# Layer 1 of a two-layer transformer as one stream by token blocks: projection chains between attention steps

## The chip, the cores and the metric

The kernel runs on the 8 cores of one Trainium2 chip. Each core computes one of 8 sequences by itself (2048 tokens, width 1024); all cores run the same program and exchange nothing. The metric is the device time of the slowest core in microseconds. Engines are TensorE (PE, matmuls into PSUM), VectorE (DVE), ScalarE (ACT), GpSimd (POOL) and SyncE (SP), which issues DMAs, as GpSimd does too.

## What is computed

Layer 0 (a linear attention with its MLP, and a gated FFN with fp4 rounding) is not touched. Layer 1, the part that changes, is this, for every sequence `x` of 2048 rows:

```python
qkv = x @ attn_W + attn_b                      # 16 heads of 64
scores = einsum('bhki,bhqi->bhkq', k, q) / 8   # masked: key <= query
prob = softmax(scores, over keys)
out = (prob applied to v) @ out_W + out_b
x = layernorm(x + out)                         # x3
x_prev = x shifted by one token, first row 0
xr = mu_r * x + (1 - mu_r) * x_prev;  xk = mu_k * x + (1 - mu_k) * x_prev
r = sigmoid(xr @ W_r.T);  k = square(relu(xk @ W_k.T))
y = layernorm(x + r * (k @ W_v.T))
```

## The kernel before

The program is written by hand: one instruction list per engine, with semaphores between them, so the order in the code is the order on each engine. Tokens come in 16 tiles of 128 rows (`TT`) and four blocks of 512 (`QC`, `CW`). Data and weights are float16, sums float32 in PSUM. PSUM is four pairs of two banks (`PSW`), one bank holds 512 columns.

Layer 0 ends with a loop over the 16 token tiles. For each, TensorE runs six chunks of gate and up matmuls (`gates`, L425) and then the down projection of the tile before (`downs`, L439), whose transposed input comes through one buffer by three DMA transposes (L1327). SyncE issues these only after the down projection before has read the buffer. The gate and up weights lie in `BIG` by chunk.

Layer 1 has four stages, and at three places all engines wait for all others (`begin`, L223). **Q, K, V**: GpSimd loads the Q and K weights (L1238) when the last up projection of the FFN has run, the V weights after the last sum, and the output weights after the last V tile. SyncE transposes the 16 tiles of `x` (L1265). TensorE runs 64 chains of eight matmuls for Q and K (L452) and 16 V tiles of 16 matmuls and two for the bias; VectorE writes all of them to SBUF (L1031 to L1045). **Attention**: `STEPS` (L199) lists 320 steps, head pair outermost, then query block, then key tile; a unit is one head pair and one query block, 4, 8, 12 or 16 steps long, 32 units in all. A step n has `scores` (L476; two matmuls for two heads, K of 64 rows, one bank each, two pairs in turn), an exponential by ScalarE (L686), for the last four steps of a unit a mask by GpSimd (L1249), and `values` (L487; two matmuls of V and two of ones for the sums of the softmax, 64 columns wide). TensorE issues `scores(n + 2)`, then `values(n)`. The last four steps of a unit have 512, 384, 256 and 128 columns. The accumulators alternate between two pairs; at a unit's end VectorE takes the reciprocal of the sums (L1056) and multiplies. **Output projection**: 16 tiles of 16 matmuls, two for the residual by an identity matrix and two for the bias; VectorE's statistics (L773), ScalarE's square root (L559) and normalization (L695), SyncE's transposes of the result, while GpSimd loads 24 pieces of weight for mixing. **Mixing**: by token block, 8 chains for k (relu L708, square L1093) with 4 tiles of r between them (sigmoid L714), then 4 output tiles (L1107, L1110, statistics, L782, store). VectorE makes the mixed inputs of a block (`mixes`, L1066: 16 pairs of L1076 and L1079) after the squares of the block before and ahead of its output tiles.

## Time and profile before

| | |
|---|---|
| median of 3 runs | 2296.99 us (2295.75 to 2298.06) |
| profiled execution | 2307.75 us |
| its span, slowest core (5) | 2306.2 us |
| spans of the 8 cores | 2281.9 to 2306.2 us |
| mean granted TensorE clock | 0.952 to 0.959 |
| busy: TensorE, VectorE, ScalarE, GpSimd | 2006, 1339, 782, 407 us |
| layer 0 to the last FFN chunk | to about 1475 us |
| Q, K, V with the last down projection | 1507 to 1698 us |
| attention | 1698 to 1998 us |
| output projection | 1998 to 2085 us |
| mixing | 2085 to 2306 us |

Times are of one profiled execution on its slowest core. A matmul is pipelined: it shows 379 ns from start to end, and the next one starts after 213 ns, so the pitch between starts is what it costs. The busy share of TensorE tells only that something was in it. The shapes behind an instruction tell which part of the array it uses: 128*128 is all of it, 64*128 two row halves, 128*64 two column halves; two matmuls on the two halves run together and stand in one row as x2.

### The profile page before, as it was taken

The page shows a single profiled execution, that of the slowest core. Times are in us where ns is not written, and L with a number is a line of the kernel's source. Part 1 is how long each engine was busy: PE and PEld are TensorE (multiplying, and loading weights), DVE is VectorE, ACT ScalarE, POOL GpSimd, SP SyncE. Part 2 cuts the span into 40 slices and gives each one's busy share as a digit, 9 for nine tenths or more (in the row PEclk, how much of TensorE's full clock was granted, in tenths as well). Part 3 has the DMA queues.
Part 4 walks back from the last instruction along what each step waited for, and adds up shares of the span by engine and source line. Part 5 has one row for each costly group of instructions (what it writes and reads, how often), then busy time and mean ns, then how long its engine had stood idle before and what let it go on. Part 6 is the DMA issues. An engine that isn't in the chain of part 4 may idle for free.

```text
span 2306.2 us, 29777 instructions; the slowest of 8 cores (2281.9 to 2306.2 us)
## 1 busy us (share of the span) xinstructions
PE 2006.0 (87%) x10108; PEld 849.4 (37%) x10108; DVE 1339.1 (58%) x2249; ACT 782.0 (34%) x1107; POOL 406.9 (18%) x553
## 2 busy tenths in 40 slices
PE   5998897698999997679999999789988989898877
PEld 2333343343444443234444444334322222233333
DVE  2767656355636464088888888634334443456665
ACT  1563433551515141012211221100048988623222
POOL 5222243033332423000000000100023232400000
PEclk9999999899999998889999999889999999999899
DMA  9993489469272729962121222490020000281001
GB/s 152 164 175 71 91 153 187 78 138 255 87 238 64 235 71 187 207 123 44 35 44 32 44 44 44 76 182 1 1 37 1 1 1 1 37 157 27 37 37 73
DMA packets 283252, 209.33 MB, mean 91 GB/s; under 512 B 224608, under 2 KB 228960, under 8 KB 282592
## 3 DMA queue, kind: packets, MB, share of 16 engines
q1 hardware_dynamic: 241632, 104.63, 22.1%
q0 software_dynamic: 41472, 102.80, 21.9%
q8 instruction: 84, 1.38, 0.2%
q14 instruction: 64, 0.52, 0.1%
HBM read 174.36 MB, written 38.27 MB: 92 GB/s over the span
## 4 chain that ended last, share of the span: by engine, by line
PE 48%; DVE 18%; ACT 9%; DMA 7%; issue 7%; SPq 7%; POOL 3%; DVEq 1%; ACTq 0%; POOLq 0%
PE ps L287 36%; ACT BIG L686 7%; PE ps L407 7%; SPq L1290 4%; DVE BST L773 3%; SPq L1265 2%; DMA BIG<-BIG 2%; DVE BIG L1079 2%; DMA ROT<-w_gate 2%; PE ps L498 1%; DMA BIG<-w2scr 1%; DVE QSC L968 1%; DVE QG L960 1%; PE ps L291 1%; PE ps L481 1%
## 5 line engine op out<-in xcount | busy, mean ns | idle before, releaser
L287 PE MATMUL ps<-BIG 128*128 128x512 f16 x5568 | 1248.4, 384 | 170.9 <-DVE ROT L1107 31.6
L287 PEld LDWEIGHTS ps<-BIG 128*128 128x128 f16 x5568 | 541.6, 99 | 855.8 <-issue 269.3
L407 PE MATMUL ps<-BIG 128*128 128x512 f16 x1024 | 239.4, 395 | 49.5 <-DMA BIG<-w2scr 43.9
L686 ACT ACTIVATE BIG<-ps 128x1024 f16<-128x1024 f32 (+1 forms) x320 | 259.4, 935 | 36.9 <-PE ps L481 36.8
L1056 DVE RECIPROCAL XST<-ps 128x512 f32<-128x512 f32 x32 | 107.5, 3358 | 170.9 <-PE ps L501 170.2
L287 PE MATMUL ps<-BIG,KVN 128*128 128x512 f16 (+1 forms) x768 | 162.5, 372 | 22.6 <-DVE bct L1018 21.6
L407 PEld LDWEIGHTS ps<-BIG 128*128 128x128 f16 x1024 | 101.2, 101 | 185.5 <-issue 79.5
L498 PE MATMUL ps<-BIG 128*64 128x512 f16 (+3 forms) x640 | 120.7, 371 | 21.0 <-POOL BIG L1249 19.9
L649 ACT ACTIVATE BIG<-ps,consts_f_s 128x512 f16<-128x512 f32 x128 | 86.9, 685 | 147.5 <-PE ps L287 146.9
L773 DVE BATCH_NORM_STATS2 BST<-ps 128x6 f32<-128x512 f32 x128 | 82.9, 690 | 79.3 <-PE ps L291 75.3
L481 PE MATMUL ps<-BIG 64*128 64x512 f16 (+3 forms) x640 | 115.7, 353 | 13.4 <-ACT BIG L686 11.3
L1147 POOL TENSOR_TENSOR bct<-bct,QG 128x1024 f16<-128x1024 f16 (+1 forms) x57 | 107.8, 1892 | 102.5 <-DVE bct L758 102.1
L1249 POOL TENSOR_TENSOR BIG<-BIG,consts_b_s 128x256 f16<-128x256 f16 x128 | 84.1, 669 | 209.9 <-ACT BIG L686 208.8
L287 PEld LDWEIGHTS ps<-BIG,KVN 128*128 128x128 f16 x768 | 75.7, 100 | 110.0 <-issue 38.9
L501 PE MATMUL ps<-BIG 128*64 128x512 f16 (+3 forms) x640 | 114.9, 350 | 0.0
L559 ACT ACTIVATE BST<-BST,EPSC 128x1 f32<-128x1 f32 x96 | 28.1, 293 | 197.7 <-DVE BST L794 115.6
L1155 POOL DMA_DIRECT2D BIG<-awq x8 | 4.3, 576 | 493.1 <-PE ps L287 493.1
L481 PEld LDWEIGHTS ps<-BIG 64*128 64x128 f16 x640 | 36.4, 93 | 130.4 <-issue 130.4
L996 DVE SCALAR_TENSOR_TENSOR BIG<-BIG,ps 128x512 f16<-128x512 f16 x32 | 19.5, 681 | 103.0 <-PE ps L421 103.0
L559 ACT ACT_TABLE_LOAD x22 | 28.2, 1283 | 135.5 <-DVE BST L775 135.5
L498 PEld LDWEIGHTS ps<-BIG 128*64 128x64 f16 x640 | 37.2, 106 | 87.2 <-issue 85.0
L672 ACT ACTIVATE XST<-ps 128x512 f16<-128x512 f32 x32 | 19.1, 597 | 147.9 <-PE ps L287 147.8
(185 smaller groups left out, 1966.8 us busy)
## 6 DMA issues: line engine op xcount, KB each, us to landing
BIG<-w2scr SPq DMA_DIRECT2D x128, 256.0 KB, 5.7
wgoA<-bct POOLq DMA_DIRECT2D x33, 256.0 KB, 4.7
w2scr<-W POOLq DMA_DIRECT2D x32, 256.0 KB, 8.7
BIG<-W POOLq DMA_DIRECT2D x32, 256.0 KB, 33.1
y<-BIG SPq DMA_DIRECT2D x16, 512.0 KB, 2.7
XST<-w_gate POOLq DMA_DIRECT2D x12, 512.0 KB, 11.2
BIG<-xT POOLq DMA_DIRECT2D x32, 128.0 KB, 21.9
ROT<-w_gate POOLq DMA_DIRECT2D x8, 512.0 KB, 12.2
```

The lines of the kernel that those rows point to most:

```text
L287: last = h.matmul(bank, lhs[j], rhs[j][b], start=(j == 0), stop=(j == n - 1 and extra is None))
L407: last = h.matmul(DB[j][half], blk(G3, k2, 512, j * 128, j * 128 + 128), blk(WAB, k2 % 8, 1024, half * 512, half * 512 + 512), start=(k2 = ...
L481: last = h.matmul(PSW[n % 2][:, hd * 512 + q0:hd * 512 + 512], blk(G2, t, T, kt * 128, kt * 128 + 128, hd * 64, hd * 64 + 64), blk(G1, t, ...
L498: h.matmul(o[hd * 64:hd * 64 + 64, q0:512], vtile(kt)[:, t * 128 + hd * 64:t * 128 + hd * 64 + 64], prob(n)[:, hd, q0:512], start=(kt == 0 ...
L501: last = h.matmul(o[hd * 64:hd * 64 + 64, 512 + q0:1024], G3[:, 0:64], prob(n)[:, hd, q0:512], start=(kt == 0), stop=(kt == 4 * qc + 3))
L649: h.activation(blk(G3, k2, 512), PSW[0 if tc else 3][:, k2 % 2 * 512:k2 % 2 * 512 + 512], AF.Gelu, bias=cols["b1"][:, k2:k2 + 1]).then_inc ...
L686: h.activation(prob(n)[:, :, q0:512], PSW[n % 2][:, :].rearrange("p (h c) -> p h c", c=512)[:, :, q0:512], AF.Exp).then_inc(*ac.inc("attn" ...
L773: h.bn_stats(BST[:, b + 6 * i:b + 6 * i + 6], src[:, i * 512:i * 512 + 512]).then_inc(*dv.inc())
L1056: h.reciprocal(s, o[:, 512:1024]).then_inc(*dv.inc())
L1147: h.tensor_tensor(q, q, QG[:, scales_at(k):scales_at(k) + w // 16].unsqueeze(2).broadcast_to([128, w // 16, 16]), op=ALU.mult).then_inc(*p ...
L1249: h.tensor_tensor(p, p, cs["trimask"][:, :].unsqueeze(1).broadcast_to([128, 2, 128]), op=ALU.mult).then_inc(*pl.inc("attn", "mask", n))
L1290: h.dma_start_transpose(out=gate_up(c, up), in_=dram["wgoA"][r0:r0 + w, :]).then_inc(*ft_ld[c].inc("ffn"))
```

## The change

The three places where all engines wait are gone, and layer 1 becomes one list.

- **Order of attention**: query block outermost, then head pair. Steps and units are otherwise the same 320 and 32.
- **Chains** (`FLOW`): one chain is eight matmuls of 512 columns for one head pair of Q or K of a block, or for half the width of a V tile or of an output tile. The 24 chains of block 0 run before attention, 8 of them (Q) ahead of the last FFN down projection. Blocks 1 to 3 (72 chains) and the output tiles 0 to 11 (24 chains) are cut in halves of four matmuls, which stand between `scores(n + 2)` and `values(n)` of fixed steps (`PLACE`): three chains per unit in query blocks 0 and 1, four in block 2, two in block 3. ScalarE writes Q, K and V out of PSUM; the V bias is added to attention's output instead of by matmuls. VectorE adds the residual to output tiles 0 to 11.
- **PSUM**: scores keep two pairs, chains take the two banks of the last, and values have one pair where they had two. VectorE therefore copies the sums and multiplies and adds the V bias first (`free`), and takes the reciprocal afterwards.
- **Weights** go into FFN chunks as these fall free: Q, K, V after the up chunks 0, 1 and 2 of the last tile, output weights after block 1's chains, weights for mixing at the first three units of block 3. The transposes of `x` block 0 are issued between the second and third hidden transpose of the last FFN tile.
- **x3** of tiles 0 to 11 is stored to DRAM, and read back by block, transposed and as rows. The standard deviation in layer 1 after the FFN comes from GpSimd by a power of -0.5, no longer from ScalarE's square root.
- **Mixing**: the mixes of block 0 stand in VectorE's list two per unit of query block 3, those of the later blocks between the squares, and the last four output tiles between the r tiles of mixing's first block.

The core of the diff (buffers, semaphores, constants and host arrays left out):

```diff
...
+        AWQ, AWK, AWV = BIG[:, 32768:40960], BIG[:, 40960:49152], BIG[:, 49152:57344]
+        OUTW = BIG[:, 57344:65536]
+        WR, WK, WV = AWQ, AWK, AWV
+        PROB, ONES = BIG[:, 69632:73728], BIG[:, 73728:73792]
+
+        def x2t(qc):
+
+            b = (57344, 61440, 0, 4096)[qc]
+            return BIG[:, b:b + 4096]
...
+        STEPS = [(t, qc, kt, max(0, kt * 128 - qc * CW)) for qc in range(QC) for t in range(NH // 2)
                  for kt in range(4 * (qc + 1))]
+        LAST = len(STEPS) - 1
+
+        def unit_end(u):
+
+            qc, t = divmod(u, 8)
+            return STEPS.index((t, qc, 4 * qc + 3, 384))
+
+        def q_chains(qc):
+            return [("q", qc, t) for t in range(8)]
+
+        def k_chains(qc):
+            return [("k", qc, t) for t in range(8)]
+
+        def v_chains(qc):
+            return [("v", qc * 4 + j, c) for j in range(4) for c in range(2)]
+
+        FLOW = q_chains(0) + k_chains(0) + v_chains(0)
+        PLACE = {}
+        for u in range(32):
+            qc, t = divmod(u, 8)
+            if qc < 2:
+                own = (q_chains(qc + 1) + k_chains(qc + 1) + v_chains(qc + 1))[3 * t:3 * t + 3]
+            elif qc == 2 and t < 4:
+                own = k_chains(3)[2 * t:2 * t + 2] + [("o", t, 0), ("o", t, 1)]
+            elif qc == 2:
+                own = (q_chains(3) + v_chains(3))[4 * t - 16:4 * t - 12]
+            else:
+                own = [("o", 4 + t, 0), ("o", 4 + t, 1)]
+            n0, steps = STEPS.index((t, qc, 0, 0)), 4 * (qc + 1)
+            for m in range(2 * len(own)):
+                at = 0 if m < 2 else 1 + (m - 2) * (steps - 1) // (2 * len(own) - 2)
+                PLACE.setdefault(n0 + at, []).append((len(FLOW) + m // 2, m % 2))
+            FLOW += own
+        CHAIN = {key: i for i, key in enumerate(FLOW)}
+        FILLED = [CHAIN["v", 4 * qc + 7, 1] for qc in range(QC - 1)] + [len(FLOW) - 1]
...
+            def flow(i, half):
+
+                kind, a, b = FLOW[i]
+                bank = PSW[3][:, i % 2 * 512:i % 2 * 512 + 512]
+                if half == 0:
+                    if i >= 2 and FLOW[i - 2][0] == "o":
+                        e.wait_ge(dv.at("flow", "sum", *FLOW[i - 2][1:]))
+                    elif i >= 2:
+                        e.wait_ge(ac.at("flow", i - 2))
+                    if kind == "o":
+                        e.wait_ge(w_ld.at("oproj"))
+                        e.wait_ge(row_l0["outb"].at("all"))
+                        e.wait_ge(dv.at("attn", "out", a // 4 * 8 + 7))
+                    else:
+                        e.wait_ge(l0_ld["aw" + kind].at("all"))
+                        e.wait_ge(x2_tr[a // 4 if kind == "v" else a].at("all"))
+                for ft in range(4 * half, 4 * half + 4):
+                    if kind == "q":
+                        last = h.matmul(bank, blk(AWQ, ft, 1024, b * 128, b * 128 + 128), blk(x2t(a), ft, CW),
+                                        start=(ft == 0), stop=(ft == 7))
+                    elif kind == "k":
+                        last = h.matmul(bank, blk(AWK, ft, 1024, b * 128, b * 128 + 128), blk(x2t(a), ft, CW),
+                                        start=(ft == 0), stop=(ft == 7))
+                    elif kind == "v":
+                        last = h.matmul(bank, blk(x2t(a // 4), ft, CW, a % 4 * 128, a % 4 * 128 + 128),
+                                        blk(AWV, ft, 1024, b * 512, b * 512 + 512), start=(ft == 0), stop=(ft == 7))
+                    else:
+                        last = h.matmul(bank, blk(q_block(a // 4), ft, CW, a % 4 * 128, a % 4 * 128 + 128),
+                                        blk(OUTW, ft, 1024, b * 512, b * 512 + 512), start=(ft == 0), stop=False)
+                if half:
+                    if kind == "o":
+                        last = h.matmul(bank, ones[0:1, 0:128], BR[0:1, 1056 + b * 512:1568 + b * 512],
+                                        start=False, stop=True)
+                    last.then_inc(*mm.inc("flow", i))
+            for i in range(8):
+                flow(i, 0)
+                flow(i, 1)
...
             downs(TT - 1)
-
-            e.wait_ge(l0_ld["awqk"].at("all"))
-            for i in range(64):
-                qk, qc, t = i // 32, i // 8 % 4, i % 8
-                if i < 4:
-                    e.wait_ge(ac.at("ffn", "silu", 95))
-                    e.wait_ge(dv.at("ffn", "h", 95))
-                else:
-                    e.wait_ge(dv.at("qkv", "qk", i - 4))
-                e.wait_ge(x2_tr[qc].at("all"))
-                chain([PS[i % 4][:, :]],
-                      [blk(QKW, 8 * qk + ft, 1024, t * 128, t * 128 + 128) for ft in range(FT)],
-                      [[blk(G4, ft, T, qc * CW, qc * CW + CW)] for ft in range(FT)]
-                      ).then_inc(*mm.inc("qkv", "qk", i))
-            e.wait_ge(l0_ld["awv"].at("all"))
-            e.wait_ge(row_l0["abv"].at("all"))
-            for tt in range(TT):
-                b = (tt % 2) * 2
-                e.wait_ge(dv.at("qkv", "qk", 63) if tt < 2 else dv.at("qkv", "v", tt - 2))
-                chain([PS[b][:, :], PS[b + 1][:, :]],
-                      [blk(G4, ft, T, tt * 128, tt * 128 + 128) for ft in range(FT)],
-                      [[blk(WAB, ft, 1024, 0, 512), blk(WAB, ft, 1024, 512, 1024)] for ft in range(FT)],
-                      (ones[0:1, 0:128], [BR[0:1, 0:512], BR[0:1, 512:1024]])).then_inc(*mm.inc("qkv", "v", tt))
-            ends("qkv")
-            begin(e, "attn")
+            for i in range(8, 24):
+                flow(i, 0)
+                flow(i, 1)
...
+                e.wait_ge(ac.at("attn", "p", n - 2) if n >= 2 else ac.at("ffn", "silu", 95))
+                if n < 2:
+                    e.wait_ge(dv.at("ffn", "h", 95))
+                e.wait_ge(ac.at("flow", CHAIN["q", qc, t]))
+                e.wait_ge(ac.at("flow", CHAIN["k", kt // 4, t]))
...
+                e.wait_ge(ac.at("flow", CHAIN["v", kt, t // 4]))
+                if kt == 0:
+                    e.wait_ge(dv.at("attn", "free", u - 1) if u else dv.at("ffn", "sum", TT - 1))
+                o = PSW[2]
...
+            for n in range(LAST + 1):
+                if n + 2 <= LAST:
                     scores(n + 2)
+                for i, half in PLACE.get(n, ()):
+                    flow(i, half)
                 values(n)
...
+            def projection(tt):
+
+                pair = PSW[2 + tt % 2]
+                if tt == 12:
+                    e.wait_ge(dv.at("attn", "free", 31))
+                elif tt == 13:
+                    e.wait_ge(dv.at("flow", "sum", 11, 1))
+                else:
+                    e.wait_ge(ac.at("oproj", "ln", tt - 2))
+                e.wait_ge(dv.at("attn", "out", 31))
+                e.wait_ge(x2_ld[tt % 4].at("oproj", tt))
...
+                        if qc == 0:
+                            projection(12 + j)
...
+            for i in range(8):
+                evicted(i)
...
             deviation("ffn", TT - 2)
+            for i in range(8, 13):
+                evicted(i)
...
                              AF.Exp).then_inc(*ac.inc("attn", "p", n))
-            ends("attn")
-            begin(e, "oproj")
-
+                for i, half in PLACE.get(n - 1, ()):
+                    if half and FLOW[i][0] != "o":
+                        evicted(i)
...
+            for u in range(32):
+                qc, t = divmod(u, 8)
+                tile = t if qc == 2 and t < 4 else 4 + t if qc == 3 else None
+                if tile is not None:
+                    for c in range(2):
+                        i = CHAIN["o", tile, c]
+                        e.wait_ge(mm.at("flow", i))
+                        e.wait_ge(x2_ld[tile % 4].at("oproj", tile))
+                        after()
+                        h.tensor_tensor(SUM[:, c * 512:c * 512 + 512], PSW[3][:, i % 2 * 512:i % 2 * 512 + 512],
+                                        X2[tile % 4][:, c * 512:c * 512 + 512], op=ALU.add
+                                        ).then_inc(*dv.inc("flow", "sum", tile, c))
+                    variance_of("flow", tile, SUM)
+                if qc == 3:
+                    mixes(0, 2 * t, 2 * t + 2)
+                o, q = PSW[2], blk(q_block(qc), t, CW)
+                e.wait_ge(mm.at("attn", "v", unit_end(u)))
+                after()
+                h.tensor_copy(XST[:, 0:512], o[:, 512:1024]).then_inc(*dv.inc())
+                after()
+                h.scalar_tensor_tensor(XST[:, 512:1024], XST[:, 0:512], cols["abv"][:, t:t + 1], o[:, 0:512],
+                                       op0=ALU.mult, op1=ALU.add).then_inc(*dv.inc("attn", "free", u))
+                if tile is not None:
+                    if tile >= 2:
+                        e.wait_ge(x3_st[tile % 2].at(tile - 2))
+                    by_deviation("flow", tile, SUM, rot(tile % 2))
+                after()
+                h.reciprocal(XST[:, 0:512], XST[:, 0:512]).then_inc(*dv.inc())
+                after()
+                h.tensor_tensor(q, XST[:, 512:1024], XST[:, 0:512], op=ALU.mult).then_inc(*dv.inc("attn", "out", u))
...
+                    if qc == 0 and i % 2:
+                        j = i // 2
+                        if j:
+                            shift_of(11 + j)
+                        e.wait_ge(mm.at("oproj", 12 + j))
+                        variance_of("oproj", 12 + j, PSW[2 + j % 2])
+                    if qc == 0 and i >= 4:
+                        mixes(1, i * 4 - 16, i * 4 - 12)
+                    elif 0 < qc < 3:
+                        mixes(qc + 1, i * 2, i * 2 + 2)
+                if qc == 0:
+                    shift_of(15)
...
+            for c, (name, buf) in enumerate((("awq", AWQ), ("awk", AWK), ("awv", AWV))):
+                e.wait_ge(mm.at("ffn", "u", 90 + c))
+                l0_weight(name, buf)
...
+            for u in range(32):
+                qc, t = divmod(u, 8)
+                if u == 8:
+                    e.wait_ge(mm.at("flow", FILLED[0]))
+                    weight(("oproj",), OUTW, "out_W")
+                if qc == 3 and t < 3:
+                    e.wait_ge(mm.at("flow", FILLED[2]))
+                    weight(("mix",), (WK, WR, WV)[t], ("W_k", "W_r", "W_v")[t])
+                for n in range(unit_end(u) - 3, unit_end(u) + 1):
+                    masked(n)
+                if qc == 2 and t < 4:
+                    rooted("flow", t)
+                elif qc == 3:
+                    rooted("flow", 4 + t)
...
+                    if tt == TT - 1 and j == 2:
+                        e.wait_ge(mm.at("ffn", "u", 93))
+                        for r in range(4):
+                            turned_block(x2t(0), r, blk(G2, r, D), x2_tr[0], "all")
...
+            for tt in range(4, 12):
+                if tt == 8:
+                    e.wait_ge(mm.at("ffn", "u", 94))
+                turned_block(x2t(tt // 4), tt % 4, blk(G2, tt, D), x2_tr[tt // 4], "all")
+            keep(TT - 2)
             keep(TT - 1)
-            turned(G4, TT - 1, blk(G2, TT - 1, D), x2_tr[QC - 1], "all")
+            for tt in range(12, 16):
+                turned_block(x2t(3), tt % 4, blk(G2, tt, D), x2_tr[3], "all")
...
+            for tt in range(12):
+                x2_tile(tt + 4)
+                e.wait_ge(dv.at("flow", "ln", tt))
+                h.dma_start(out=dram["x3scr"][tt * 128:(tt + 1) * 128, :], in_=rot(tt % 2)).then_inc(*x3_st[tt % 2].inc(tt))
+                if tt == 3:
+                    e.wait_ge(x3_st[0].at(2))
+                    e.wait_ge(x3_st[1].at(3))
+                    e.wait_ge(mm.at("flow", FILLED[1]))
+                    x3_block(0)
+            e.wait_ge(mm.at("attn", "v", LAST))
+            x3_block(1)
+            e.wait_ge(x3_st[0].at(10))
+            e.wait_ge(x3_st[1].at(11))
+            x3_block(2)
...
```

## Rows read from the trace of the kernel before

**Rows 1.** Busy time by stage: stretch, then PE, PEld, DVE, ACT, POOL, clock, DMA, GB/s.

```profile
1507.00:1698.00 191.00, 188.00 (x848) 80.44 (x848) 72.00 (x104) 0.29 (x1) 5.31 (x10) 0.99 0.25 46
1517.00:1628.30 111.30, 111.30 (x518) 50.47 (x516) 50.25 (x70) 0.29 (x1) 4.24 (x8) 1.00 0.31 63
1698.00:1998.00 300.00, 266.06 (x1918) 83.58 (x1916) 126.42 (x63) 260.70 (x321) 87.23 (x134) 0.98 0.05 8
1998.00:2085.00 87.00, 78.06 (x321) 30.03 (x322) 45.80 (x106) 21.06 (x28) 12.73 (x24) 0.92 0.80 135
2085.00:2306.00 221.00, 173.67 (x769) 76.16 (x768) 135.54 (x267) 53.24 (x77) 0.00 (x0) 0.90 0.12 43
```

**Rows 2.** TensorE's waits in layer 1: total us, times, longest us.

```profile
PE ps L287 <- DVE ROT L1107: 31.6, 3, 10.5
PE ps L287 <- DMA BIG<-BIG: 22.2, 1, 22.2
PE ps L498 <- POOL BIG L1249: 19.9, 33, 2.4
PE ps L481 <- ACT BIG L686: 11.3, 31, 2.4
```

**Rows 3.** TensorE's timeline in attention: start, us, line, out<-in, shape, count.

```profile
1735.39 0.39 PE L481 MATMUL ps<-BIG 64*128 64x512 f16 x2
1735.71 0.41 PE L498 MATMUL ps<-BIG 128*64 128x512 f16 x2
1735.95 0.38 PE L501 MATMUL ps<-BIG 128*64 128x512 f16 x2
1736.31 0.34 PE L481 MATMUL ps<-BIG 64*128 64x384 f16 x2
...
1738.25 0.41 PE L501 MATMUL ps<-BIG 128*64 128x512 f16 x2
1738.59 0.23 PE L481 MATMUL ps<-BIG 64*128 64x128 f16 x2
```

**Rows 4.** TensorE's timeline over V tiles; the wait before in brackets.

```profile
1630.46 3.61 PE L287 MATMUL ps<-BIG 128*128 128x512 f16 x16 [1.01 <-DVE BIG L1041]
...
1634.54 3.63 PE L287 MATMUL ps<-BIG 128*128 128x512 f16 x16
```

**Rows 5.** Timeline of all engines where layer 0 ends, 1436 to 1512 us.

```profile
1462.39 0.69 DVE L1018 TENSOR_TENSOR XST<-ps,XST 128x512 f16<-128x512 f32 x1
...
1485.37 7.18 SPq L1327 DMA_TRANSPOSE BIG<-XST  x2
...
1492.65 10.21 SPq L1327 DMA_TRANSPOSE BIG<-BIG  x1
...
1507.40 4.86 PE L287 MATMUL ps<-BIG 128*128 128x512 f16 x13 [22.17 <-DMA BIG<-BIG]
```

**Rows 6.** DMA queues from 1476 to 1512 us: packets, MB, share of 16 engines.

```profile
q0 software_dynamic: 2304, 4.20, 72.0%
```

**Rows 7.** Groups of instructions in mixing, 2085 to 2306 us: busy, mean ns, idle before.

```profile
L1079 DVE SCALAR_TENSOR_TENSOR BIG<-BIG,OMU 128x512 f16<-128x512 f16 x48 | 36.1, 752 | 5.0
...
L708 ACT ACTIVATE BIG<-ps 128x512 f16<-128x512 f32 x32 | 18.6, 594 | 17.0 <-PE ps L287 17.0
L1076 DVE TENSOR_SCALAR BIG<-BIG,consts_f_s 128x512 f16<-128x512 f16 x48 | 16.7, 348 | 0.3
...
L1093 DVE TENSOR_TENSOR BIG<-BIG 128x512 f16<-128x512 f16 x32 | 13.3, 424 | 61.5 <-ACT BIG L708 61.4
```

**Rows 8.** VectorE's timeline in the last mixing block.

```profile
2283.27 1.29 DVE L1107 TENSOR_TENSOR ROT<-ps,BIG 128x512 f16<-128x512 f32 x2 [5.86 <-PE ps L287]
...
2292.10 1.29 DVE L1107 TENSOR_TENSOR ROT<-ps,BIG 128x512 f16<-128x512 f32 x2
...
2297.03 1.29 DVE L1107 TENSOR_TENSOR ROT<-ps,BIG 128x512 f16<-128x512 f32 x2
```

**Rows 9.** Groups of instructions in attention, 1698 to 1998 us.

```profile
L1056 DVE RECIPROCAL XST<-ps 128x512 f32<-128x512 f32 x32 | 107.5, 3358 | 170.9 <-PE ps L501 170.2
```

More of the change, by code:

```diff
@@ L292, in chain @@
                 return last
-            def ends(stage):
-                h.drain().then_inc(*pe_end.inc(stage))
             for idx, (kind, n) in enumerate(RING):
@@ L551, in act_program @@
             e.wait_ge(const_ld.at("all"))
-            def ends(stage):
-                h.drain().then_inc(*ac_end.inc(stage))
             def deviation(stage, tt):
@@ L721, in dve_program @@
             e.wait_ge(const_ld.at("all"))
-            def ends(stage):
-                h.drain().then_inc(*dv_end.inc(stage))
             def after():
@@ L1258, in sp_program @@
+            for tt in range(12, 16):
+                rooted("oproj", tt)
+            for tt in range(TT):
+                rooted("mix", tt)
         def sp_program(h):
```

298 lines of the change are left out of this document (149 added, 149 removed).

## The prediction

> **What bounds the kernel now.** I read, in this order: the busy table by stage of layer 1, TensorE's waits, the DMA view and the queue's timeline where layer 0 ends, and then single attention steps. The change touches nothing before the last FFN tile of layer 0, so everything up to 1475 us stays. The stretch table [rows 1] gives what is left: Q, K and V with the last FFN down projection 191 us, attention 300 us, output projection 87 us, mixing 221 us. In the first TensorE works without a break at full clock. In attention ScalarE is busy 261 of 300 us and TensorE 266. In the projection the DMA engines are at 0.80 and TensorE loses 9 us. In mixing TensorE is busy 174 of 221 us. TensorE's waits [rows 2] name the holes: 31.6 us (3 times 10.5) for VectorE's multiply L1107 in mixing, 22.2 us for one transpose before the last down projection, 19.9 us for GpSimd's mask, 11.3 us for an exponential.
>
> The question of the case is whether attention, which looks bound by ScalarE, leaves TensorE room for chains. The single steps answer it [rows 3]. Scores start every 0.92 us (1735.39, 1736.31), but inside that: scores to values 0.32, values to ones 0.24, and ones to the next scores 0.34 (1738.25 to 1738.59) even where TensorE has fallen behind after a mask and no exponential holds it. So a full step costs TensorE about 0.88 us of its own (bounds 0.87 and 0.90), against 0.64 for three streams of 512 columns: 0.11 goes at scores to values and 0.13 at ones to scores, where the shape of the array changes between 64*128 and 128*64. The room is 0.04 us a step, not 0.27. TensorE is the second bound, right under ScalarE.
>
> **The change part by part.** One chain of eight 512-column matmuls costs 111.3/64 = 1.74 us (the 64 of Q and K, 1517.0 to 1628.3, [rows 1]). A bias pair adds 0.45: V tiles start every 4.08 us (1630.46, 1634.54, [rows 4]) where the 16 matmuls of a tile take 3.6 to the end of the last.
>
> (1) Start of layer 1. Weight loads now wait for single FFN chunks instead of the last one. The first up projection of the last tile is read by VectorE at 1462.4 [rows 5], so the loads start there and not at 1476. Their price: the software queue held 72.0% of 36 us for 16 loads, 1.62 us each [rows 6]; 24 loads need 39 us of all DMA engines, so they end near 1502 at the earliest. What TensorE needs first is the Q weight (8 loads, there by about 1476) and the transposes of x block 0. But SyncE puts these behind its wait for the down projection of tile 14 and behind two hidden transposes, and that point is 1485.4 [rows 5]. There two transposes held the queue 7.2 us and the third 10.2 us while loads ran. Four more now stand in the same queue beside the same loads. They get through when the loads drain, so I let TensorE start at 1507.4 as before; bounds: 1495 if transposes cost only the 3.6 us of the first two, 1515 if each costs 10. The order is then 8 Q chains 13.9, down projection of tile 15 9.5 (44 matmuls at 1.74/8), 8 K and 8 V chains 27.8: 51.2 us. Attention begins at 1507.4 + 51.2 + 1.4 = 1560, where it began at 1698. Vector and ScalarE have the evictions (0.6 us of every 1.74, [rows 7]) hidden; ScalarE now stands in evictions ahead of the square root of tile 14, and what waits for that (normalizing tiles 14 and 15, their store and transposes) is first read by query block 2's chains, over 100 us later.
>
> (2) Attention. TensorE's own time for today's steps: 224 full ones at 0.88 and 32 of each narrower kind (0.72, 0.56, 0.40) are 197 + 54 = 251 us; of today's 300 the other 49 are the waits of [rows 2] (31) and the pace of the exponentials. Added: 72 Q, K and V chains and 24 projection chains, 96 x 1.74 = 167 us, and 24 bias matmuls, 5 us. The halves form 152 groups (4, 5, 7 and 3 per unit of the four query blocks, 8 units each), each with one change of shape more than today. The trace shows no change between 128*128 and either small shape; nearest are the 0.11 and 0.13 above, and I take 0.11, 17 us. Bounds: 0, and 0.24 (both changes that are seen, on top of today's). ScalarE: 300 us at today's pace and 72 evictions of 0.59 [rows 7], 343 us: no longer the bound. Stalls for masks and exponentials shrink, as chains stand in front of most value steps; in block 3 the diagonal steps have no chain. I keep 18 of the 49 us (bounds 5 and 40). Each unit now frees the single accumulator by a copy and a multiply-add, 0.65 each from PSUM [rows 8] and 1.6 us with gaps, behind which TensorE's next values wait; it has one scores step and a whole chain, 2.1 us, in front. Where a projection tile's sum and statistics stand before the copy late in the unit (block 2, four units), about 1 us each shows: 4 us. Attention: 251 + 167 + 5 + 17 + 18 + 4 = 462 us, from 1560 to 2022. The reciprocal, 3.36 us [rows 9], now follows the release and is read by a projection much later. Store and reload of x3, the masks, the power on GpSimd and the loads for mixing (24 x 1.62 = 39 us within 110) lie beside this.
>
> The Trainium skill, TensorEngine Tiling (Array Packing), section Key Properties, says that changing the tiling mode drains TensorE. The trace agrees with 0.11 and 0.13 us at each change [rows 3]; the rule speaks against cutting chains into halves, and the sum would be 17 us lower without it.
>
> (3) Mixing with the last four projections. Today a block's 16 mixes (0.35 + 0.75 us with gaps, 1.12 together, 17.9 us; [rows 7]) sit between the squares and the first L1107, and TensorE waits 10.5 us for each of three blocks. Now they go between squares; for later blocks a first-column fix adds some 0.2 x 16. VectorE has 3.4 of squares + 17.9 + 3.4 = 24.7 us in a phase in which TensorE has 16 chain-equivalents, 27.8 us. But VectorE comes out of the output tiles late: a tile costs it 4.93 us (2292.10 to 2297.03, [rows 8]), four and their start 24 us, where TensorE needs 14. So the period is 24 + 24.7 - 2.6 = 46 us against 55.6 today ((221 - 26.5 of tail - 27.8 of first chains)/3, [rows 1, 8]): what is late next is the last square, behind VectorE's own tiles. First block: 27.8 + 4 x 4.1 = 44 us, then 5 us wait for the normalization of tile 15, which VectorE reaches behind four mixes. Ends from attention's end: first outputs at 44, next block's chains at 63, outputs at 93.5, 139.5 and 181 (TensorE again sets the last: 14 + 27.8), and the tail from there to the end, 26.5 us today (first L1107 at 2283.3 less a chain, to 2306.2), so 208 us.
>
> **How it adds up.** 2022 + 208 = 2230 us of span against 2306.2, 76 us less. The profiled execution took 2307.75 and the median of three runs is 2296.99; the difference is taken off the median: 2220.
>
> **The rivals.**
> A. The room is real: the 0.24 us a step is slack that TensorE uses once the work is there (for: it starts only when exponentials end in most rows; against: the 0.34 where nothing holds it). Then TensorE has 174 + 172 us and ScalarE 343, attention about 378 (the same 22 us of stalls, and 10 for steps in which one or the other sets the pace), and the time is 2220 - 84 = 2136.
> B. The single accumulator: VectorE gets to the copy late in all units, not four, as statistics, mixes and reciprocals queue there. 1 us in each of 32 units, 2250. For: it has over 11 us of work per unit in block 3; against: 17 us units.
> C. Slower: the change of shape. If going from a small shape to 128*128 and back costs not 0.11 but 0.7 us per group (a drain on both sides, a weight load that nothing hides), 152 x 0.59 = 90 us eat more than the whole gain: 2310. It decides from 0.61 us (76/152 + 0.11). For: the switch is paid 152 times; against: the two changes that are seen cost a fifth of that. This is what the rule of the Trainium skill named above would do if drains to the full array are dearer; no row here shows them.
> D. The front does not move: the transposes of block 0 come out of the queue later than I think, up to 1530. 2243.
>
> **Chances.** Forecast 0.64 (own range 2190 to 2255: groups from 0 to 0.24 us is -17 to +20, the stalls -13 to +22, the start -12 to +8), A 0.14, B 0.08, D 0.08, C 0.06. The range runs from 2155, halfway to A, to 2280, which holds B, D and the dear ends together, and leaves out A and C. This kernel's measurement tells 0.2% (4.6 us) from no change: faster 0.92, within 0.02, slower 0.06, all of it in C.
>
> **What the profile after would show.** Right: TensorE's first wait ends near 1507 on a transpose of x block 0; attention begins near 1560; TensorE above 95% busy in it with steps without a chain still at 0.88; units of some 8, 12, 18 and 17 us; TensorE's 10.5 us waits for L1107 gone and short ones for the last square in their place. Wrong: unit lengths near 14 us in blocks 2 and 3 (A), rows "waits for DVE XST" of a microsecond per unit (B), more than 0.3 us around each half chain (C), a granted clock that falls under the 0.98 of today's attention.

## The result: 2267.55 us, and the profile after

The changed kernel takes 2267.55 us (median of 10 runs; before, 2302.55 us over 10 runs in the same comparison). The ratio is 0.9844, 95% interval 0.9817 to 0.9871: 36 us less (30 to 42), where 77 less was forecast. Direction and range held, the size did not: less than half of the forecast gain is there. In some executions the cores of one die show a lower granted clock and a time some per cent longer; ratios leave these out, and two experiments below (the front with the transposes first, and the change without mixing's order) had too few others for a ratio.

The profiled execution took 2265.53 us with a span of 2264.0. From its page, the head and the first line:

```profile
span 2264.0 us, 29849 instructions; the slowest of 8 cores (2229.3 to 2264.0 us)
...
PE 1985.7 (88%) x10052; PEld 828.6 (37%) x10052; DVE 1354.0 (60%) x2291; ACT 813.9 (36%) x1151; POOL 434.6 (19%) x584
```

Busy time by stage, as in [rows 1]: from the first Q chain to the first scores, attention, and from the last values to the end:

```profile
1505.20:1558.70 53.50, 53.47 (x236) 23.61 (x236) 4.36 (x12) 16.94 (x26) 0.00 (x0) 0.95 0.45 90
1558.70:2042.70 484.00, 445.24 (x2709) 143.14 (x2709) 239.51 (x239) 310.14 (x394) 116.44 (x172) 1.00 0.17 33
2042.70:2264.00 221.30, 193.19 (x852) 84.19 (x852) 152.69 (x329) 41.49 (x53) 14.31 (x21) 0.93 0.23 68
```

And TensorE's waits from 1470 us on, against [rows 2]:

```profile
PE ps L515 <- DMA BIG<-BIG: 26.8, 1, 26.8
PE ps L547 <- ACT BIG L783: 22.1, 33, 2.7
PE ps L565 <- POOL BIG L1383: 9.3, 23, 0.7
PE ps L337 <- DVE BIG L1208: 7.7, 2, 4.2
PE ps L565 <- DVE XST L1194: 6.8, 5, 1.9
PE ps L337 <- ACT BIG L792: 5.6, 2, 3.5
```

The three waits of 10.5 us for VectorE's multiply are gone. The hole in front (L515) is still there, and waits for exponentials (L547 for L783) went from 11.3 to 22.1 us. Attention is 484 us, with TensorE busy in 445 of them and ScalarE in 310: its bound changed hands.

Where the time went is best read from four stretches, since layer 0, which nothing here touches, differs by up to 30 us between cores and executions, and the later stretches hardly at all. Means over the 8 cores, worked out from the first and last start of each kind of matmul and each core's span:

| us | before | forecast | after |
|---|---|---|---|
| hole ahead of the first matmul after the last FFN gates | 21.2 | 22.2 | 24.2 |
| from there to the first scores | 190.5 | 52.6 | 53.0 |
| first scores to last values | 298.8 | 462 | 483.2 |
| last values to end | 308.6 | 208 | 218.4 |
| sum | 819.1 | 744.8 | 778.8 |

40 us less by this table; 34 us of the forecast's gain are missing, 21 in attention, 10 after it, 2 at the front. (The 4 us between these 40 and the 36 of the ratio are not placed.)

### The profile page after: what moved, and what is told of

The parts are those of the page before. It is cut to its first block, busy times and chain, and to the rows that moved or that the text cites. A ratio compares the mean times of both kernels' runs of the same rounds, so it can differ in the third digit from the quotient of the medians.

```text
span 2264.0 us, 29849 instructions; the slowest of 8 cores (2229.3 to 2264.0 us)
## 1 busy us (share of the span) xinstructions
PE 1985.7 (88%) x10052; PEld 828.6 (37%) x10052; DVE 1354.0 (60%) x2291; ACT 813.9 (36%) x1151; POOL 434.6 (19%) x584
## 3 DMA queue, kind: packets, MB, share of 16 engines
q0 software_dynamic: 41440, 102.80, 22.1%
## 4 chain that ended last, share of the span: by engine, by line
PE 57%; DVE 17%; issue 7%; SPq 6%; ACT 5%; DMA 5%; POOL 2%; DVEq 1%; POOLq 0%; ACTq 0%
PE ps L337 31%; PE ps L454 7%; SPq L1437 4%; PE ps L547 3%; PE ps L565 3%; PE ps L515 3%; DVE BST L864 3%; PE ps L521 3%; PE ps L518 2%; ACT BIG L783 2%; PE ps L524 2%; PE ps L568 2%; DVE QSC L1061 2%; DVE QG L1053 2%; DMA BIG<-w2scr 1%
## 5 line engine op out<-in xcount | busy, mean ns | idle before, releaser
L337 PE MATMUL ps<-BIG 128*128 128x512 f16 x4608 | 1030.2, 383 | 113.6 <-ACT BIG L708 31.7
L337 PEld LDWEIGHTS ps<-BIG 128*128 128x128 f16 x4608 | 449.1, 99 | 674.2 <-issue 190.1
L783 ACT ACTIVATE BIG<-ps 128x1024 f16<-128x1024 f32 (+1 forms) x320 | 268.3, 900 | 75.0 <-PE ps L547 75.0
L454 PE MATMUL ps<-BIG 128*128 128x512 f16 x1024 | 236.6, 392 | 49.0 <-DMA BIG<-w2scr 43.5
L1383 POOL TENSOR_TENSOR BIG<-BIG,consts_b_s 128x256 f16<-128x256 f16 x128 | 92.2, 732 | 439.4 <-ACT BIG L783 438.6
L454 PEld LDWEIGHTS ps<-BIG 128*128 128x128 f16 x1024 | 100.8, 100 | 183.1 <-issue 76.3
L547 PE MATMUL ps<-BIG 64*128 64x512 f16 (+3 forms) x640 | 114.6, 353 | 22.5 <-ACT BIG L783 22.1
L1192 DVE COPY XST<-ps 128x512 f32<-128x512 f32 x32 | 22.1, 692 | 165.1 <-PE ps L568 164.6
L864 DVE BATCH_NORM_STATS2 BST<-ps 128x6 f32<-128x512 f32 x104 | 67.4, 690 | 73.7 <-PE ps L341 70.5
L1201 DVE RECIPROCAL XST<-XST 128x512 f32<-128x512 f32 x32 | 107.3, 3353 | 3.3
L515 PE MATMUL ps<-BIG 128*128 128x512 f16 x256 | 65.5, 398 | 26.8 <-DMA BIG<-BIG 26.8
L547 PEld LDWEIGHTS ps<-BIG 64*128 64x128 f16 x640 | 32.3, 92 | 135.8 <-issue 134.7
L565 PEld LDWEIGHTS ps<-BIG 128*64 128x64 f16 x640 | 35.9, 106 | 109.2 <-issue 108.1
## 6 DMA issues: line engine op xcount, KB each, us to landing
BIG<-xT POOLq DMA_DIRECT2D x32, 128.0 KB, 22.1
```

Source lines behind the costliest of these rows:

```text
L337: last = h.matmul(bank, lhs[j], rhs[j][b], start=(j == 0), stop=(j == n - 1 and extra is None))
L454: last = h.matmul(DB[j][half], blk(G3, k2, 512, j * 128, j * 128 + 128), blk(WAB, k2 % 8, 1024, half * 512, half * 512 + 512), start=(k2 = ...
L515: last = h.matmul(bank, blk(AWQ, ft, 1024, b * 128, b * 128 + 128), blk(x2t(a), ft, CW), start=(ft == 0), stop=(ft == 7))
L547: last = h.matmul(PSW[n % 2][:, hd * 512 + q0:hd * 512 + 512], blk(k_block(kt // 4), t, CW, kt % 4 * 128, kt % 4 * 128 + 128, hd * 64, hd ...
L565: h.matmul(o[hd * 64:hd * 64 + 64, q0:512], vtile(kt)[:, t * 128 + hd * 64:t * 128 + hd * 64 + 64], prob(n)[:, hd, q0:512], start=(kt == 0 ...
L783: h.activation(prob(n)[:, :, q0:512], PSW[n % 2][:, :].rearrange("p (h c) -> p h c", c=512)[:, :, q0:512], AF.Exp).then_inc(*ac.inc("attn" ...
```

## Experiments

Every kernel ran beside the kernel before. What a part does is read from its own stretch, where an effect of 2 us is plain; whole times are given with their ratio to the kernel before. Theory T says that the missing 21 us are waits made by the order of the lists; its rival U, that TensorE's work sets the length and waits only move. Attention is counted here to the last values, 483.2 us in the changed kernel; the expectations of the next three experiments count it to the last scores, 480.5 us on most cores.

**Evictions one exponential later.** ScalarE's list had each eviction right behind the exponential of the next step. (Where `EVICT` is filled is left out; the comments tell its rule.)

```diff
-                for i, half in PLACE.get(n - 1, ()):
-                    if half and FLOW[i][0] != "o":
-                        evicted(i)
+                for i in EVICT.get(n, ()):   # n = chain's last step + 2, or + 1
+                    evicted(i)               # if its bank is needed within 3 steps
```

> The eviction of a chain by ScalarE stands one exponential later (behind the exponential two steps after the chain's second half) wherever the bank is not needed within three steps. Theory T (list order): in the changed kernel ScalarE stands idle in front of an eviction whose chain TensorE has not ended (1.35 us at 1666.9) while the next scores are already in PSUM, and TensorE's 22.1 us of waits for exponentials come from that. Then these waits fall to under 8 us and attention goes from 480.5 us (the same on six cores) to 465 to 470. Rival U (TensorE's own work sets the length, the waits are only where its slack shows): waits move to other places, attention stays at 478 to 481. Total: T about 0.6% below the changed kernel, U the same.

What it is about, in the timeline of the changed kernel (start, length, engine, line; idle before in brackets):

```profile
1665.48 0.39 PE L547 MATMUL ps<-BIG 64*128 64x512 f16 x2
...
1665.81 1.04 PE L518 MATMUL ps<-BIG 128*128 128x512 f16 x4
...
1666.94 0.69 ACT L764 ACTIVATE BIG<-ps,consts_f_s 128x512 f16<-128x512 f32 x1 [1.35 <-PE ps L518]
...
1667.53 1.93 ACT L783 ACTIVATE BIG<-ps 128x1024 f16<-128x1024 f32 x2
...
1668.68 0.39 PE L547 MATMUL ps<-BIG 64*128 64x512 f16 x2 [0.95 <-ACT BIG L783]
```

The scores of 1665.48 are done before 1665.9, but ScalarE stands in front of the eviction of the chain that TensorE starts only behind them. It evicts at 1666.94, exponentiates at 1667.53, and TensorE then waits 0.95 us for the exponential. Measured: attention 462.4 us (461.0 to 464.2), 20.8 less, ratio 0.9749 (0.9644 to 0.9855). TensorE's waits in that kernel:

```profile
PE ps L571 <- POOL BIG L1388: 9.3, 23, 0.7
...
PE ps L571 <- DVE XST L1199: 6.8, 5, 1.9
...
PE ps L553 <- ACT BIG L789: 2.7, 1, 2.7
```

22.1 us of waits became 2.7, the others didn't move. T holds and U falls; the gain is larger than T's own 10 to 15 us (to the last scores it is 460.1 us, where 465 to 470 was expected). Attention is now what the forecast had written, 462.

**Mixes at the unit's start** (block 3), the two lines `if qc == 3: mixes(0, 2 * t, 2 * t + 2)` moved ahead of the sums:

> In query block 3 VectorE makes its two mixes per unit at the unit's start and not right ahead of the diagonal steps. Theory T: the masks of block 3 take 0.91 us each and not 0.67 because VectorE's mixes run beside them, and TensorE waits 9.3 us for masks there; with the mixes elsewhere masks go back to 0.67, the waits for masks fall by 3 to 5 us and attention is 476 to 478 us. Rival (the masks are slow for another cause, for example the weight loads that GpSimd issues): masks stay at 0.9 us and attention at 480.5.

Attention 479.6 us, 3.6 less; ratio 0.9805 (0.9696 to 0.9913). GpSimd's masks in block 3, the changed kernel first, then this one (count, busy us, mean ns):

```profile
L1383 POOL TENSOR_TENSOR BIG<-BIG,consts_b_s 128x256 f16<-128x256 f16 x32 | 28.2, 907 | 106.7 <-ACT BIG L783 106.7
```

```profile
L1383 POOL TENSOR_TENSOR BIG<-BIG,consts_b_s 128x256 f16<-128x256 f16 x32 | 21.1, 669 | 111.6 <-ACT BIG L783 111.3
```

The same 32 masks on the same data take 0.91 us beside VectorE's mixes and 0.67 without, and the waits for masks in attention fell from 8.6 to 4.7 us, while those for exponentials rose from 22.1 to 24.1. This is as expected (477.9 us to the last scores, for 476 to 478).

**And the second chain on the diagonal**, `at = (0, 0, 12, 13)[m] if qc == 3 else ...` on top:

> As the kernel with the mixes first, and the second chain of each unit of query block 3 has its halves at steps 12 and 13 (were 1 and 8), in front of the first two masked value steps. Theory T: TensorE's mask waits in block 3 (9.3 us) are covered by chain matmuls that cost the same anywhere; attention falls by 5 to 8 us more than with the mixes alone, to 469 to 473. Rival: the sum of that chain and its statistics now reach VectorE late, the single accumulator is freed late, and what is won at the masks comes back as waits for the multiply-add L1194, so that attention is 476 or more.

Attention 477.0 us, 6.1 less than the changed kernel, and no mask wait left. To the last scores it is 475.0, between the theory's 469 to 473 and the rival's 476. From the last values to the end the time grew from 218.4 to 222.6, with a wait of 2.1 us for the last attention output, which stands behind the late sum in VectorE's list. In sum nearly 2 us worse than the mixes alone (ratio 0.9785, 0.9661 to 0.9909). The rival was right in kind and wrong in place: waits for the release stayed at 6.8 us, and what was won came back behind attention.

**Uncut chains**, on top of the later evictions:

```diff
-                at = 0 if m < 2 else 1 + (m - 2) * (steps - 1) // (2 * len(own) - 2)
+                at = m // 2 * steps // len(own)
```

> On top of the later evictions, chains are not cut: both halves stand in one step, spread evenly over the unit, so TensorE changes shape 96 times for them and not 152. If a group costs 0.11 us and nothing else, attention goes from 461 to 464 us down to 455 to 458. If going to the full array and back costs 0.6 us (the forecast's rival C, the drain), it falls by over 30 us. Rival: a whole chain of 1.74 us in one place leaves ScalarE without scores and the steps after it run at ScalarE's pace of 0.92 us, so that attention stays at 462 or grows.

Attention 458.2 us, at the upper end of what was expected and 4.2 less for 56 groups less: 0.075 us a group. Some waits for exponentials came back (8.7 us, was 2.7) and waits for the release fell (2.0, was 6.8); with these net 1.2 us counted it is 0.10. Ratio 0.9714 (0.9669 to 0.976). A dear change of shape is excluded. The changed kernel's own timeline has the price directly:

```profile
1932.38 0.39 PE L547 MATMUL ps<-BIG 64*128 64x512 f16 x2
1932.70 1.04 PE L524 MATMUL ps<-BIG 128*128 128x512 f16 x4
1933.66 0.41 PE L565 MATMUL ps<-BIG 128*64 128x512 f16 x2
...
1934.22 0.39 PE L547 MATMUL ps<-BIG 64*128 64x512 f16 x2
1934.54 0.41 PE L565 MATMUL ps<-BIG 128*64 128x512 f16 x2
...
1935.09 0.39 PE L547 MATMUL ps<-BIG 64*128 64x512 f16 x2
```

Scores to chain 0.32, as scores to values; four matmuls are 4 x 0.213 = 0.85, and the values start 0.96 later: 0.11 for the change from 128*128 to 128*64. A step without a chain is 0.87.

**Block 1's chains ahead of attention**, on top of the later evictions (24 more chains in front, none in block 0's units):

> On top of the later evictions, the 24 chains of block 1 run ahead of attention with those of block 0 and the units of query block 0 have none. This prices interleaving by itself. Theory T (TensorE's own work adds up, interleaving hides little): the stretch from the first Q chain to the first scores grows from 52.8 by 41.8 to 95 us; the units of query block 0 fall from 8.3 us to 4 to 5.5 (2.6 of steps, mask waits, and the release of the single accumulator, 1.6 us, now without a chain in front), so attention is 426 to 440 and the sum 6 to 19 us above the kernel with later evictions. Rival A of the forecast (attention has free room on TensorE): block 0's units keep nearly their length and the sum grows by over 30 us.

From first chain to first scores 94.5 us (41.7 more); attention 442.3 us, 20.1 less, a little over the expected 440. The sum is 21.5 us worse, just over the upper end of 19, ratio 0.9847 (0.9773 to 0.992). So about half of block 1's chains is hidden where they are interleaved, of which 12.5 us are not idle time of steps: TensorE's waits for the release of the single accumulator rose from 6.8 to 19.3 us, since no chain stands in front of the first values. The other 9 us were not looked into. Rival A (over 30) falls too.

**Front: V load held back**, one wait in GpSimd's list, `if c == 2: e.wait_ge(x2_tr[0].at("all"))`:

> The load of the V weights waits until x block 0 is transposed. Theory: the hole of 26.8 us on core 3 (21.0 on core 4) ahead of the first Q chain is the transposes of block 0 standing behind 24 weight loads; with 16 loads (26 us of DMA time from 1462) they end near 1490 and the first chain starts 8 to 12 us earlier, all of which stays in the total, since the V weights are first needed 37 us later. Rival (the transposes are slow by themselves or held by the down projection before): the hole stays within 3 us. A second rival: the V weights then come late and the same time is lost before V chain 16.

The hole fell from 24.2 to 12.5 us on average (10.3 to 14.3), ratio 0.9721 (0.9563 to 0.9879). This is the theory's 8 to 12. From first chain to first scores is 53.4 us (0.4 more), so V was not late.

**Front: transposes first, K and V loads behind them:**

> The changed kernel with the four transposes of x block 0 issued before the wait for the down projection of tile 14, and with the K and V weight loads waiting for them; the Q weights load as before. With the V load alone held back the hole before the first Q chain fell from 24.2 to 12.5 us (means of 8 cores). Theory (queue order and contention make the hole, in that order): it falls to 0 to 4 us, the hidden transposes of tile 15 then compete with the K and V loads and TensorE waits 0 to 8 us ahead of the last down projection: 12 to 22 us less in all, against the changed kernel. Rival: the transposes themselves are slow beside any load, and the same 12 us as with the V load are all there is.

The hole is gone, but TensorE waits 13.8 us (10.9 to 17.8) ahead of the last down projection, whose hidden transposes now meet the K and V loads; 0 to 8 us were expected there. Net 10.4 us, where the theory had 12 to 22: the rival was right, that no more is to be had than with the V load alone. It took 2254.47 us in its profiled execution; there is no ratio for it. In the changed kernel SyncE's queue shows what the loads do:

```profile
1478.55 6.01 SPq L1483 DMA_TRANSPOSE BIG<-XST  x2
1484.61 18.53 SPq L1472 DMA_TRANSPOSE BIG<-BIG  x4
1503.24 1.23 SPq L1483 DMA_TRANSPOSE BIG<-BIG  x1
1504.50 2.63 SPq L1472 DMA_TRANSPOSE BIG<-BIG  x2
```

Four transposes of 128x1024 hold the queue 18.5 us, most of it while the last of 24 loads run, and later ones 1.2 to 1.3 us each when the loads have ended.

**Squares on ScalarE:**

```diff
-                    h.tensor_tensor(k_act(i), k_act(i), k_act(i), op=ALU.mult).then_inc(...)
+                    h.activation(k_act(i), k_act(i), AF.Square).then_inc(*ac.inc("mix", "sq", n))
```

> The changed kernel with the squares of mixing made by ScalarE behind its relu instead of by VectorE. Theory: VectorE sets mixing's pace (7.7 us of TensorE's waits for the last square of a block); 3.4 us of squares less per block and the last square no longer behind two mixes bring the stretch from the last values to the end from 218.2 to 207 to 212 us. Rival: VectorE is not the bound, or ScalarE reloads its table for each square (1.28 us a load), and the stretch stays at 218 or grows.

From the last values to the end 208.8 us, 9.6 less; within the expected 207 to 212; all 7.7 us of waits for the last square are gone. Ratio 0.978 (0.9729 to 0.9832).

**One part of the change on the kernel before: mixes between squares.**

```diff
                     h.tensor_tensor(k_act(i), k_act(i), k_act(i), op=ALU.mult)...
-                if qc + 1 < QC:
-                    mixes(qc + 1, 0, 16)
+                    if qc + 1 < QC:
+                        mixes(qc + 1, i * 2, i * 2 + 2)
```

> The kernel before with one part of the change alone: the mixes of the next block between the squares, two after each (without the first-column fix, which that layout doesn't need). The three waits of 10.5 us for L1107 go. By the forecast's working VectorE's squares (3.4) and mixes (17.9) then follow its four output tiles and their start (24): a period of 24 + 21.3 - 2.2 = 43 us against 55.6, so mixing falls from 221 by 30 to 38 us, if this part stands by itself. Rival: the gain of mixing in the changed kernel came from the earlier mixes of block 0 and the stored x3, and here it is under 20 us.

2270.65 us, ratio 0.986 (0.9844 to 0.9877), 32 us less: two moved lines give nearly what the whole change gives, and the two intervals overlap. From the last values to the end 272.7 us, 35.9 less, within the expected 30 to 38. TensorE's timeline over the middle blocks:

```profile
2127.74 41.71 PE L287 MATMUL ps<-BIG 128*128 128x512 f16 x192 [1.34 <-ACT BIG L708]
2171.29 41.78 PE L287 MATMUL ps<-BIG 128*128 128x512 f16 x192 [1.83 <-ACT BIG L708]
```

and the same in the changed kernel:

```profile
2142.95 44.33 PE L337 MATMUL ps<-BIG 128*128 128x512 f16 x192 [3.55 <-DVE BIG L1208]
2191.46 57.79 PE L337 MATMUL ps<-BIG 128*128 128x512 f16 x256 [4.17 <-DVE BIG L1208]
```

A block takes 43.5 us (2127.74 to 2171.29) in the former and 48.5 in the latter (47.5 on core 4). The 192 matmuls themselves take 41.7 and 44.3.

**The change without that part**: in the changed kernel the 16 mixes stand again behind the last square.

> The changed kernel with one part undone: the mixes of the next block stand again between the last square and the output tiles, all 16 together. Theory (the change is two changes: the new order of mixing gives about 36 us, as on the kernel before by itself, and the stream of chains through attention gives about 4): from the last values to the end 245 to 256 us instead of 218.4, attention unchanged at 483, and the time within 0.4% of the kernel before, ratio 0.994 to 1.004. Rival (the stream is what gives the gain, and the order of mixing overlaps with it): at least half of the gain is kept, ratio below 0.992.

There is no ratio; the one execution to go by took 2290.26 us, beside 2297 to 2314 of the kernel before. On cores 0 to 3 the last values to the end take 249.2 us (expected 245 to 256) and attention 483.7, and the waits of mixing are back:

```profile
PE ps L337 <- DVE ROT L1232: 41.9, 3, 16.7
```

With the front of the changed kernel (24.2 and 53.0) the sum of the table above is 810 us: 9 less than before. The stream by itself gives about 9 us by this sum, and the order of mixing the other 31. The rival, that the stream keeps at least half of the gain, falls by the stretches; a ratio that would settle it is missing.

**All that helped, together**: later evictions, uncut chains, mixes at the unit's start, projection chains first in block 2's units, squares on ScalarE, the last normalization ahead of the mixes, and the third order of the front.

```diff
-                own = k_chains(3)[2 * t:2 * t + 2] + [("o", t, 0), ("o", t, 1)]
+                own = [("o", t, 0), ("o", t, 1)] + k_chains(3)[2 * t:2 * t + 2]
...
+                if tt == TT - 1:                     # SyncE, ahead of the wait for "d", tt - 1
+                    e.wait_ge(mm.at("ffn", "u", 93))
+                    for r in range(4):
+                        turned_block(x2t(0), r, blk(G2, r, D), x2_tr[0], "all")
...
+                if c == 2:                           # GpSimd, ahead of the V load
+                    e.wait_ge(hq_tr.at("ffn", TT - 1))
```

> All that helped, together: later evictions, uncut chains, the mixes of block 0 at the unit's start, in block 2 the projection chains ahead of the K chains of a unit (VectorE's sum and statistics then end before the accumulator's release), squares on ScalarE, the normalization of tile 15 ahead of the last mixes, and at the front the transposes of x block 0 ahead of the wait for tile 14, with only the V load held back until the hidden transposes of tile 15 have landed. Theory (the parts lie in different stretches and add): hole at the front 2 to 8 us (was 24.2) with under 4 us ahead of the last down projection; attention 450 to 455 (457.6 less 3 to 5 for masks and 1 to 2 for the release); last values to end 200 to 207. Sum against the changed kernel 55 to 65 us less, 2200 to 2212 us, ratio to the kernel before 0.955 to 0.963. Rival (waits move: what is taken away in one place is waited for in the next): at most half of it, over 2232.

2203.77 us (2197.41 to 2208.78), ratio to the kernel before 0.9566 (0.9545 to 0.9586): 98 us less than before, 64 less than the changed kernel. The stretches are 9.8, 53.4, 453.6 and 205.9 us, 56 less in sum than the changed kernel's. Core 4's windows and waits:

```profile
1546.90:1999.10 452.20, 436.38 (x2711) 146.88 (x2711) 233.48 (x239) 314.87 (x394) 107.92 (x172) 1.00 0.18 35
1999.10:2205.00 205.90, 186.63 (x852) 82.36 (x852) 141.54 (x297) 61.53 (x85) 14.48 (x21) 0.97 0.25 73
```

```profile
PE ps L553 <- ACT BIG L789: 10.8, 24, 2.7
PE ps L521 <- DMA BIG<-BIG: 10.4, 1, 10.4
PE ps L571 <- POOL BIG L1390: 4.7, 9, 0.5
PE ps L343 <- ACT BIG L797: 2.6, 1, 2.6
```

The parts add: attention is 29.6 us less, where later evictions, uncut chains and the earlier mixes gave 20.8, 4.2 and 3.6; the time after it 12.5 less, where the squares gave 9.6. The projection chains first and the earlier normalization were not tried by themselves. Only the hole in front is over its 2 to 8 us.

## The forecast, step by step

- **The front** held: 53.0 us from the first chain to the first scores for 52.6. The first chain's 1505.2 for 1507.4 is in part luck, as layer 0's gates ended at 1478.4 on this core and at 1485.2 on the one that the forecast was read from. The hole is 3 us longer than before on the mean of the cores, with eight more loads beside the transposes (without these eight it was 12.5 us).
- **TensorE's own work in attention** held: 0.87 us a full step (0.88), 0.11 a group (0.11), 1.73 a chain. The waits are 38 us (22.1, 9.3 and 6.8), so TensorE's own part of the measured 483 is 445, for 440 in the four terms 251 + 167 + 5 + 17; these 5 us are not placed.
- **The term that failed**: "Stalls for masks and exponentials shrink ... I keep 18 of the 49 us (bounds 5 and 40)", with 4 us for the release. Waits for masks did shrink (19.9 to 9.3), those for exponentials doubled (11.3 to 22.1), and the release took 6.8. I had counted 43 us of evictions as work that ScalarE has room for, and had not asked what is queued behind the instruction that waits: an eviction waits for its chain, and the next exponential, whose scores are ready, waits with it. Moving it one place gave 20.8 us back and met the 462 of the forecast, with 18.8 us of waits left where the forecast had 22.
- **After attention** the forecast was 10 us short: "208 us". The waits were right in cause and nearly in size: 5.6 us for the normalizations of tiles 14 and 15 (forecast 5, with tile 14 taken as ready), and 3.55 and 4.17 for the last square behind VectorE's tiles (L1208; forecast 46 us a block less 41.8 of work, 4.2). What the sum put at nothing is the clock behind these waits: all chains and outputs were priced at full clock, and behind the three long waits they took some 6 us more (last section). The kernel before had shown it, in the row 2130.17 there. Some 2 us more are the start and the four projections, priced at 4.1 us each, the price of a V tile, though they have 20 matmuls and not 18; and from the first matmul of the last four output tiles to the end it took 28.6 us, for 26.5.
- **Rivals.** A, free room on TensorE, is refuted by the steps of 0.87 and by block 1 ahead. B, release late in all units, is refuted: 5 waits. C, the dear change of shape, is refuted by 0.11 us a group in the timeline and 0.075 to 0.10 by the uncut chains. The Trainium skill's rule in TensorEngine Tiling (Array Packing), Key Properties, that a change of mode drains, agrees with the 0.11 us and is a small term here. D, the front, was 2 us of its 23.
- **What was not asked**: what each half of the change gives alone. Working (3) of the forecast had a gain of 100 us after attention, of which about 65 (12 of the 16 tiles in 87 us) is projection work that only moves into attention; the rest is mixing's order, which gives 36 us there on the kernel before and 31 on the changed one.

## What to carry to other kernels

A stage bound by one engine has room for another engine's work only as far as that engine's own steps leave it: measure the step where the first bound is absent (here 0.88 of 0.92 us), not the streaming time. When work is interleaved, look at the second list, too: an instruction that waits for the inserted work must not stand ahead of one whose data are ready. And try the small part of a large change by itself: two moved lines gave nearly the whole gain here, and seven small changes, most of them to the order of the lists, gave 64 us more.

## What the runs showed of the hardware beyond that

GpSimd and VectorE slow each other. Beside VectorE's mixes a mask took 0.91 us for 0.67, and the mixes in block 3 took 0.99 and 0.55 us (L1168 and L1165). With the mixes at the unit's start, away from the masks, they take 0.75 and 0.35, as in mixing. The changed kernel first, then the kernel with the mixes moved:

```profile
L1168 DVE SCALAR_TENSOR_TENSOR BIG<-BIG,OMU 128x511 f16<-128x511 f16 x16 | 15.8, 986 | 2.0 <-DVE BIG L1165 0.5
L1165 DVE TENSOR_SCALAR BIG<-BIG,consts_f_s 128x512 f16<-128x512 f16 x16 | 8.8, 553 | 0.9
```

```profile
L1168 DVE SCALAR_TENSOR_TENSOR BIG<-BIG,OMU 128x511 f16<-128x511 f16 x16 | 12.0, 751 | 1.7
L1165 DVE TENSOR_SCALAR BIG<-BIG,consts_f_s 128x512 f16<-128x512 f16 x16 | 5.6, 351 | 0.9
```

The Trainium skill, GPSIMD Engine Reference, Key points, has GpSimd share its SBUF interfaces with VectorE, with contention where the VectorE instruction has two SBUF inputs or runs in a 2-port perf mode. L1168 has two SBUF inputs, and the trace agrees. L1165 has one and was slowed too; whether it runs in such a mode no row here shows.

A wait in mixing mostly costs more than its length. Windows of the changed kernel, just behind the wait of 3.55 us and after:

```profile
2142.90:2149.20 6.30, 6.25 (x17) 2.29 (x18) 2.39 (x6) 0.00 (x0) 0.00 (x0) 0.55 0.01 3
2149.20:2159.00 9.80, 9.80 (x47) 4.45 (x46) 8.37 (x16) 0.00 (x0) 1.36 (x2) 1.00 0.00 0
```

The granted clock is 0.55 for 6.3 us, near the lower of the two levels (1.2 of 2.4 GHz), and the 192 matmuls take 44.3 us; behind waits of 1.3 to 1.8 us in the kernel before with mixes between squares they take 41.7. The cost varies from core to core. The same place on core 4, and on core 7, where the clock stayed at 1.00:

```profile
2109.97 43.29 PE L337 MATMUL ps<-BIG 128*128 128x512 f16 x192 [3.56 <-DVE BIG L1208]
...
2131.05 41.60 PE L337 MATMUL ps<-BIG 128*128 128x512 f16 x192 [3.54 <-DVE BIG L1208]
```

So the wait cost 2.6, 1.6 and 0 us beyond its length. The three waits of over 3 us together cost about 6 us on cores 3 and 4, an estimate from the lengths of the matmul rows behind them against the same numbers of matmuls at full clock. In the kernel before, a wait of 10.5 us stood in each of three blocks, and the first 64 matmuls behind the first took 16.8 us, where at full clock 13.9 are due:

```profile
2130.17 16.79 PE L287 MATMUL ps<-BIG 128*128 128x512 f16 x64 [10.52 <-DVE ROT L1107]
```
